# Two streams for the halves of the rows, from the first attention's last units to the second attention

**Profile.** How to read it: one execution, slowest core, us unless ns; L and a number is a source line. 1 busy time by engine, 2 the same in 40 slices (tenths; PEclk the granted TensorE clock), 3 DMA queues, 4 the chain that set the end, 5 groups by cost and what they waited for, 6 DMA issues and landing times. The chain is left out here.

```text
span 93.4 us, 2384 instructions; the slowest of 8 cores (92.4 to 93.4 us)
## 1 busy us (share of the span) xinstructions
PE 84.5 (90%) x920; PEld 75.6 (81%) x920; DVE 63.9 (68%) x179; ACT 58.6 (63%) x140; POOL 44.2 (47%) x69
## 2 busy tenths in 40 slices
PE   4967999999999989999999998999999999999910
PEld 4954978888979779878888875889999999998900
DVE  5952277899568968378993505644898878898480
ACT  2324366896537996567995644039985999997000
POOL 1899899899000403149999995230000003441330
PEclk9999999999999999999999999999999999999999
DMA  1979999998500000000000000000000000000001
GB/s 17 316 117 240 290 289 282 286 373 340 218 14 4 7 0 4 0 0 0 0 7 0 7 0 0 0 0 0 7 0 0 0 0 0 0 11 0 0 0 56
DMA packets 2671, 6.74 MB, mean 72 GB/s; under 512 B 719, under 2 KB 1616, under 8 KB 2276
## 3 DMA queue, kind: packets, MB, share of 16 engines
q1 hardware_dynamic: 2308, 6.32, 23.0%
q10 hardware_dynamic: 288, 0.19, 0.7%
q0 software_dynamic: 64, 0.08, 0.4%
HBM read 6.46 MB, written 0.13 MB: 71 GB/s over the span
## 5 line engine op out<-in xcount | busy, mean ns | idle before, releaser
L974 DVE TENSOR_REDUCE mxs<-BK 128x2 fp32r<-128x512 f32 (+1 forms) x28 | 17.7, 685 | 3.5 <-PE BK L366 2.2
L279 PE MATMUL BK<-zeros 128*128 128x256 f32 x82 | 15.6, 324 | 1.7 <-DVE zeros L1105 1.2
L785 ACT ACTIVATE P<-BK 128x512 f32<-128x512 f32 (+1 forms) x28 | 14.3, 570 | 2.5 <-PE BK L412 2.4
L279 PEld LDWEIGHTS BK<-zeros 128*128 128x128 f32 x82 | 12.5, 216 | 2.2 <-DVE zeros L1105 1.2
L806 ACT ACTIVATE P<-BK,late 128x256 f32<-128x256 f32 x32 | 12.6, 478 | 1.1 <-PE BK L520 0.9
L1092 DVE TENSOR_TENSOR stacks_sb<-P,stacks_sb 128x512 fp32r<-128x512 f32 x16 | 11.3, 718 | 1.7 <-ACT stacks_sb L812 1.4
L1220 POOL TENSOR_TENSOR w1l<-w1raw,w1h 128x1024 fp32r<-128x1024 f32 x4 | 9.4, 2371 | 3.3 <-DVE lo_q L952 3.3
L545 PE MATMUL BK<-stacks_sb,w2h 128*128 128x256 f32 x32 | 9.4, 295 | 0.2 <-DVE stacks_sb L1092 0.2
L1220 POOL TENSOR_TENSOR w2l<-w2raw,w2h 128x1024 fp32r<-128x1024 f32 x4 | 9.4, 2379 | 0.0
L391 PE MATMUL BK<-stacks_sb 32*128 32x128 f32 (+1 forms) x112 | 9.3, 282 | 0.0
L546 PE MATMUL BK<-stacks_sb,w2l 128*128 128x256 f32 x32 | 8.9, 279 | 0.0
(11 more groups left out here) (240 smaller groups left out, 209.1 us busy)
## 6 DMA issues: line engine op xcount, KB each, us to landing
w1raw<-in_w SPq DMA_DIRECT2D x2, 1024.0 KB, 11.1
w2raw<-in_w SPq DMA_DIRECT2D x1, 2048.0 KB, 18.8
late<-in_late SPq DMA_DIRECT2D x1, 472.0 KB, 6.7
wkv<-in_kv SPq DMA_DIRECT2D x1, 320.0 KB, 8.8
wqo<-in_qo SPq DMA_DIRECT2D x1, 320.0 KB, 9.8
wkv<-in_kv SPq DMA_DIRECT2D x1, 256.0 KB, 3.6
wqo<-in_qo SPq DMA_DIRECT2D x1, 256.0 KB, 6.9
cin<-in_ctx ACTq DMA_DIRECT2D x1, 128.0 KB, 3.1
```

The costliest lines, as they stand in the source:

```text
L279: pe.matmul(dst, zeros[:, 0:128], zeros[:], start=start, stop=True, skip_group_check=True)
L785: act.activation(P[:, at:at + len(ts) * w], bank(kbank(2 * n + j), 0, len(ts) * w), ACT.Exp, scale=SCALE).then_inc(s["exp_sb"], 1)
L974: dve.tensor_reduce(mxs[l][:, q, at:at + len(ts)], BK[:, QBANKS[l][n][j]].rearrange("p (h k) -> p h k", k=keys), AX, ALU.max).then_inc(s[" ...
```

**Old kernel.**

| what | value |
|---|---|
| time, median of 3 runs | 95.62 us (95.52 to 95.71) |
| span of the profiled execution, slowest core | 93.4 us (cores 92.4 to 93.4) |
| granted TensorE clock, mean of a core | 0.987 to 1.000 |
| busy share PE, DVE, ACT, POOL | 90%, 68%, 63%, 47% |
| first scores of the first attention's last two units, to their last exponential | about 20 to 24 us |
| first division to the second attention's first scores | 26.27 to 40.28 us |
| second attention, to the end of its weighing | 40.28 to 55.85 us |
| experts and end | from about 62 us |

**Reference program.**

```python
x = x + tanh(g_xattn[0]) * attention0(LN(x), ctx)      # 16 heads of 8, a fixed mask
x = x + tanh(g_ffn[0])   * mx_linear(LN(x))            # rows and weight rounded to FP6 in blocks of 32
x = x + tanh(g_xattn[1]) * attention1(LN(x), ctx, bias, key mask)   # 16 heads of 8
x = x + tanh(g_ffn[1])   * moe(LN(x))                  # 8 experts, 128 -> 512 -> 128, top 2 by router, own layer norm
```

**Modification.**

- In the first attention, the second half's rows are weighed, divided and projected between the units of the first half; the first half follows later. From there to the second attention's queries each half has its own sequence, and VectorE alternates between them.
- The FP6 quantisation of the linear layer's weight goes between the maxima of the first attention's units 0 to 3; before, it came after all of them.
- The second attention starts when the second half's queries are there. The first half's turn, projection, row products (`query_rows`) and spreading stand between its units 1 and 4; `bias_of_output(1)` stands between the two weighings of the first half.
- ScalarE's pieces of `w1h` and `w2h` are placed anew: of `w2h`, a quarter before the second attention's unit 4, six eighths between and behind the units that follow, the last of them behind `turned_on(1, 0)`. GpSimd does not wait for `lo_q` any more before `w1l`.
- The root of the layer norm behind the first attention is taken by halves, banks of PSUM are assigned anew, and several groups of dummy products go or change their place.

The core of the diff:

```diff
@@ -56,11 +56,13 @@
              (0, LEFT, (0, 1, 2, 3)), (0, RIGHT, (0, 1, 2, 3))],
          1: [(half, rg, ts) for half in (1, 0) for ts in ((0, 1), (2, 3)) for rg in (LEFT, RIGHT)]}
 
-QBANKS = {0: [(0, 1), (2, 7)] * 3, 1: [(0, 1), (2, 7), (0, 1), (2, 7), (0, 1), (2, 7), (1, 2), (7, 1)]}
-QFREE = {0: [(2 * n - 3, 2 * n - 2) for n in range(6)],
-         1: [(2 * n - 3, 2 * n - 2) for n in range(6)] + [(10, 11), (12, 13)]}
-
-WBANK = {0: {1: 0, 0: 1}, 1: {1: 0, 0: 2}}
+
+QBANKS = {0: [(0, 1), (2, 7), (0, 1), (2, 7), (0, 1), (2, 0)],
+          1: [(0, 1), (2, 7), (0, 1), (2, 0), (1, 2), (7, 1), (2, 7), (1, 2)]}
+QFREE = {0: [(2 * n - 3, 2 * n - 2) for n in range(5)] + [(7, 9)],
+         1: [(0, 0), (0, 0), (1, 2), (3, 5), (6, 7), (0, 9), (10, 11), (12, 13)]}
+
+WBANK = {0: {1: 7, 0: 1}, 1: {1: 0, 0: 2}}
 
 WIDTH = {(0, 1): 64 + 128, (0, 0): 128, (1, 1): S, (1, 0): S}
...
@@ -592,94 +601,100 @@
             pe.wait_ge(s["v0_sb"], 2)
             pe.wait_ge(s["bvT_sb"], 1)
             pe.wait_ge(s["neg_set"], 2)
-            for n in range(1, 6):
+            for n in range(1, 4):
                 scores(0, n)
 
+            row_scores(0, 4)
             pe.wait_ge(s["exp_sb"], 8)
             weigh(0, 1, 0)
             weigh(0, 1, 1).then_inc(s["weighed_ps"], 1)
-            pe.wait_ge(s["exp_sb"], 12)
-            weigh(0, 0, 0)
-            weigh(0, 0, 1).then_inc(s["weighed_ps"], 1)
+            subtract(0, 4)
             turn_weighed(0, 1)
             pe.wait_ge(s["qo0_in"], 16)
             bias_of_output(0)
-            turn_weighed(0, 0)
-
-            pe.wait_ge(s["kv1_in"], 16)
+            row_scores(0, 5)
             turn_on(0, 1)
-            project("k", 1, KMAIN[1], ctxT)
-            turn_on(0, 0)
+            subtract(0, 5, (0,))
             project_on(0, 1)
+            subtract(0, 5, (1,))
+            pe.wait_ge(s["exp_sb"], 10)
             pe.wait_ge(s["wdq_sb"], 1)
             pe.transpose(bank(4, 0, 128), wdq[:], ident).then_inc(s["wdT_ps"], 1)
-            keep_warm("on", bank(3))
-            project_on(0, 0)
+            pe.wait_ge(s["exp_sb"], 12)
             pe.wait_ge(s["biased_sb"], 1)
+            weigh(0, 0, 0)
+            weigh(0, 0, 1).then_inc(s["weighed_ps"], 1)
+
+            pe.wait_ge(s["kv1_in"], 16)
+            project("k", 1, KMAIN[1], ctxT)
+            pe.wait_ge(s["x1_sb"], 1)
             values(1)
+            turn_weighed(0, 0)
             pe.wait_ge(s["kb_row"], 1)
             pe.wait_ge(s["place_set"], 3)
             stack_rows("k", 1, (0, 1))
+            turn_on(0, 0)
             pe.wait_ge(s["wdT_sb"], 1)
-            stack_rows("k", 1, (2, 3))
+            stack_rows("k", 1, (2,))
             pe.wait_ge(s["hi_k"], 2)
             pe.matmul(KMAIN[1], neg_eye, hi["k"][:], start=False, stop=True, skip_group_check=True).then_inc(s["left_k1"], 1)
+            project_on(0, 0)
+            stack_rows("k", 1, (3,))
+            quantised(1)
+            spread_high("k", range(NT))
+            project_ffn(1)
             pe.wait_ge(s["x1_sb"], 2)
-            keep_warm("x1", MAIN)
+            query_rows(1)
             pe.wait_ge(s["lo_k"], 2)
-            spread_high("k", range(NT))
             spread_low("k", 1, range(NT))
-
-            pe.wait_ge(s["chain_step"], QUANT_STEPS + 8)
-            keep_warm("fp6", MAIN)
+            pe.wait_ge(s["x2_sb"], 1)
+            keep_warm("stats1", bank(1))
+            pe.wait_ge(s["ln_rstd"], 4)
+            keep_warm("root", bank(1))
             pe.wait_ge(s["v1_sb"], 4)
-            query_rows(1)
-            pe.wait_ge(s["chain_step"], QUANT_STEPS + 16)
-            keep_warm("fp6", bank(1))
-
-            for k, q in enumerate((1, 0)):
-                pe.wait_ge(s["xd_sb"], k + 1)
-                pe.transpose(TURNED_XD[q], xd[:, q * NB:q * NB + NB].rearrange("p n k -> p (n k)"), ident).then_inc(s["xdT_ps"], 1)
-            pe.wait_ge(s["wdT_sb"], 1)
-            pe.wait_ge(s["ks_sb"], 3)
+            turn_query(1)
             keep_warm("xd", bank(1))
-            for k, q in enumerate((1, 0)):
-                pe.wait_ge(s["xdT_sb"], k + 1)
-                pe.matmul(FFN[q], half(xdT, q), wdT[:], start=True, stop=True, skip_group_check=True).then_inc(s["ffn_ps"], 1)
-            query_rows(0)
-            keep_warm("x2", bank(1))
-            pe.wait_ge(s["x2_sb"], 1)
-            pe.wait_ge(s["qo1_in"], 16)
-            bias_of_output(1)
-            keep_warm("stats1", bank(1))
-            pe.wait_ge(s["ln_rstd"], 3)
-            keep_warm("root", bank(1))
-            turn_query(1)
-            keep_warm("turned", bank(1))
+            quantised(0)
             project_query(1)
             keep_warm("main_q", bank(1))
-            turn_query(0)
+            project_ffn(0)
             query_spread(spread_hi["q"], hi["q"], 1, "hi_q", False)
             query_spread(spread_lo["q"], lo["q"], 1, "lo_q", True)
-            project_query(0)
-            keep_warm("columns", bank(1))
             first_columns(1)
             for m in range(2):
                 for j in range(2):
                     query_score(1, 0, j, m)
             pe.wait_ge(s["ks_sb"], 3)
+            pe.wait_ge(s["x2_sb"], 2)
             scores(1, 0)
-            pe.wait_ge(s["qa_sb"], 5)
-            for n in range(1, 6):
-                scores(1, n)
+            pe.wait_ge(s["qa_sb"], 3)
+
+            scores(1, 1)
+            turn_query(0)
+            row_scores(1, 2)
+            project_query(0)
+            subtract(1, 2)
+            scores(1, 3)
+            pe.wait_ge(s["lo_q"], 3)
+            query_rows(0)
+            query_spread(spread_hi["q"], hi["q"], 0, "hi_q", False)
+            query_spread(spread_lo["q"], lo["q"], 0, "lo_q", True)
+            pe.wait_ge(s["v1_sb"], 4)
             pe.wait_ge(s["exp_sb"], 20)
             weigh(1, 1, 0).then_inc(s["weighed_first_ps"], 1)
+            pe.wait_ge(s["qa_sb"], 4)
+            for m in range(2):
+                for j in range(2):
+                    query_score(1, 4, j, m)
             weigh(1, 1, 1).then_inc(s["weighed_ps"], 1)
-            scores(1, 6)
-            scores(1, 7)
+            pe.wait_ge(s["qa_sb"], 5)
+            for n in range(4, 8):
+                scores(1, n)
             pe.wait_ge(s["exp_sb"], 24)
             weigh(1, 0, 0)
             pe.wait_ge(s["exp_sb"], 28)
+            pe.wait_ge(s["qo1_in"], 16)
+            bias_of_output(1)
             weigh(1, 0, 1).then_inc(s["weighed_ps"], 1)
             turn_weighed(1, 1)
...
+                m = E * FB * 128 // 8
+                last = act.activation(w2h[:, k * m:k * m + m], w2raw[:, k * m:k * m + m], ACT.Copy)
+                if k % 2 == 1:
+                    last.then_inc(s["w2h_sb"], 1)
+
+            def turned_quantised(q):
+                copy(half(xdT, q), TURNED_XD[q], "xdT_ps", 2 - q, "xdT_sb", scale=0.5)
 
             def relu(e):
                 for f in range(FB):
...
@@ -838,18 +863,22 @@
             act.wait_ge(s["cst_in"], 16)
             act.activation(gate[:], c("gates"), ACT.Tanh).then_inc(s["gates_sb"], 1)
             copy(bvT[:], TURNED_BV, "bvT_ps", 1, "bvT_sb")
-            for n in range(6):
+            for n in range(4):
                 exp_unit(0, n)
-                if n in (1, 2):
-                    split_high(w1h, w1raw, n - 1, "w1_in0", 16, "w1h_sb")
-            for q in (1, 0):
-                weighed(0, q)
-            for q in (1, 0):
-                turned_on(0, q)
-
+                if n == 1:
+                    split_high(w1h, w1raw, 0, "w1_in0", 16, "w1h_sb")
+            split_high(w1h, w1raw, 1, "w1_in0", 16, "w1h_sb")
+            act.activation(ffn_b[:], c("ffn_b"), ACT.Copy, scale=gate[:, 1:2]).then_inc(s["bias_sb"], 1)
+            weighed(0, 1)
+            exp_unit(0, 4)
+            turned_on(0, 1)
+            exp_unit(0, 5)
+            copy(wdT[:], bank(4, 0, 128), "wdT_ps", 1, "wdT_sb", scale=0.5)
+            weighed(0, 0)
             high_part("k", 1, KMAIN[1])
-            copy(wdT[:], bank(4, 0, 128), "wdT_ps", 1, "wdT_sb", scale=0.5)
+            turned_on(0, 0)
             split_high(w1h, w1raw, 2, "w1_in1", 16, "w1h_sb")
+            turned_quantised(1)
             act.wait_ge(s["left_k1"], 1)
             act.activation(lo["k"][:], KMAIN[1], ACT.Identity, bias=bias("k", 1)).then_inc(s["lo_k"], 1)
             act.wait_ge(s["v_ps"], 2)
@@ -859,39 +888,35 @@
                     act.activation(vst[1][:, kt, slot::2, HD * slot:HD * slot + HD],
                                    half(VALUES[1], kt).rearrange("p (h d) -> p h d", d=HD)[:, slot::2], ACT.Copy,
                                    scale=keepc[:, kt:kt + 1]).then_inc(s["v1_sb"], 1)
-            act.wait_ge(s["late_in"], 16)
-            act.activation(ffn_b[:], c("ffn_b"), ACT.Copy, scale=gate[:, 1:2]).then_inc(s["bias_sb"], 1)
+            normed_query(1)
+            turned_query(1)
+            turned_quantised(0)
+            high_query(1)
```

(182 more changed lines are left out.)

3 lines of the change are left out of this document (removed).

**After the run.** Change in run time: +21.3%.

The changed kernel took 115.6 us (median of 6 runs, 115.41 to 115.87) against 95.36 us in the same rounds: 20 us slower, ratio 1.213 (95% interval 1.206 to 1.221). Some cores lose their clock and others do not, and the slowest core sets the time. In four of the six runs, the profiled one (115.4 us) among them, one die's cores lost more of the clock than the other's, but all six lie within 0.5 us of each other; the ratio is that of the other two.

The account below looks back on a forecast made before the run. Bound taken as a dependent chain between the attentions, then TensorE in the second attention. Terms -0.5 + 1.4 + 0.3 + 1.1 gave +2.3 us; allowing for a little more chain gain, 97.6 us, range 95.2 to 99.2.

Parts of the forecast that it names:

- the right side: Whole kernel: slower at chance 0.77, faster 0.19, within 0.2% 0.04.
- filled by dummy products: Between the attentions: one dependent chain through all engines, 14.0 us, during which dummy products fill TensorE.
- Division 1.8 us earlier: First attention: the second half's division comes 1.8 us earlier, no longer waiting for the first half's last units.
- 1 to 1.5 us given back in the chain: Between the attentions: interleaved work of the other half and later operands give back 1 to 1.5 us.
- predicted 0.5: Start of the second attention: its first scores come 0.5 us earlier.
- its strongest counter-case: Chain really shortens: first scores 4 us earlier, at 36.3 us, kernel ends at about 94.4 us; faster had chance 0.19.
- 1.1 us at the root behind ScalarE's last piece: Root after the second attention: ScalarE's late w2h piece delays GpSimd's low part, so the root starts 1.1 us later.
- 1.7 us more in the second attention: Second attention: about 1.4 us of work moved into TensorE's full stretch, plus about 0.3 us for late exponentials.
- the moved products: Second attention: first half's row products (0.64 us), turn, projection and output bias, together about 1.4 us on TensorE.
- 0.3 us behind ScalarE: Second attention: four more ScalarE pieces of 0.63 us push the last exponentials past TensorE by about 0.3 us.

**Why the prediction named the right side and missed the size.**

The kernel went from 95.4 to 115.6 us. The prediction said slower, 97.6 us with a range up to 99.2, and missed the time by 18 us. The main cause is TensorE's clock. On the slowest cores it fell to half after 45 us and stayed there through the second attention; 18 products of zeros put into TensorE's waits before that, with no other work added or taken away, took the kernel from 115.6 to 105.6 us. The side was not luck: with that filling, and with the one VectorE step that GpSimd holds moved away from it, the kernel was still slower, at 100.7 us against 94.7. But only 2.3 of the 20 us were forecast, and most of the rest came by a way that the prediction does not name.

**The step that failed: the chain's dummy products were counted as filling.** The prediction said that TensorE is "filled by dummy products" between the attentions, and its sum has no term for what happens when they go: it priced the change as if TensorE would run as fast with fewer of them. The change left 13 of 32. Before, TensorE was busy 6.89 of the 7 us ahead of the second attention's first maxima; after, 5.20 of 7. Then the granted clock fell to 0.50 on six of eight cores, and 28 us of TensorE's work stood where 15.2 us had stood, 10.7 us of it by the clock (from first scores to turned rows 29.5 us on core 4, which fell, and 18.8 on core 0, which did not). With 18 products put back in, TensorE was busy 6.89 of 7 us again and no core fell there.

The Trainium skill says in "TensorE: Matmul & The Clock Gate", Part 1, that the engine's default state is the throttled one and activity releases it. By that rule, the trace agrees for the fall: the granted clock is 0.99 in the thin stretch, 0.51 behind it, and 1.00 with the gaps filled. It does not agree for the release: TensorE was then busy 28.00 of 28 us and the clock came back only at about 73 us, some 27 us after the fall, and the measurement decides. What ended the fall no run shows. Which core falls changes from run to run, and what decides it was not shown: cores 0 and 4 were equally thin, and only core 4 fell.

**A step that was missing: the early quantisation beside GpSimd.** The prediction gave the ten steps of the linear weight's quantisation no price between VectorE's maxima of the first attention. The last of them took 3.39 us instead of about 0.3, because GpSimd was making `kb_lo` (a row of 256 numbers) and then a `w1l` piece. TensorE waited 3.45 us for the maxima behind it, its clock fell there too, and the first division came 4.2 us later than before on that core (29.66 against 25.42), where the prediction had it 1.8 us earlier. The kernel before with this one part alone took 102.9 us against 95.0, an 8 us loss. With GpSimd's piece moved out of the way the step took 0.91 us, and put where GpSimd is idle, 0.28.

The wait is not all of the first fall: at 0.28 us, with no wait of TensorE over 0.3 us near it, two of eight cores still lost the clock at 21 us for some 4 us. Before, TensorE was busy 2.00 of the 2 us from 17 to 19 us; here it was busy 1.79 and 1.71 us on those two, and 1.72 on core 4, which did not fall. What thins it, and what picks the cores, was not run.

The Trainium skill, "SBUF — State Buffer", section "Who interferes with whom", says that a VectorE instruction with two SBUF inputs contends with a GpSimd instruction that reads SBUF, and that `tensor_reduce` never does. By that rule, the trace agrees: the held step reads two tiles in SBUF, and the maxima, reductions out of PSUM, took 0.68 us each beside the later `w1l` pieces, which is their mean over the whole run. A second input is not needed for a hold, though. In the kernel before with the early quantisation alone, on two of eight cores the step ahead, with one input in SBUF, was the held one (3.30 us on core 1), and the last step then took 0.29. The kernel before had a hint: a step of the same quantisation, also with one input, took 0.69 us for four numbers a partition on its slowest core and 1.40 to 1.60 on the others, where the same operation on the rows takes 0.17, and it ended at 22.9 us, together with GpSimd's piece.

**The order's own cost: right in kind, too small in one term.** With GpSimd's piece moved away, the quantisation's last step put behind the maxima and the 18 products added, a core that kept the full clock was still 4.4 us longer than before (96.9 against 92.5), where the prediction summed 2.3. The measured values below are of that core (core 4) and of the same core before.

- Division 1.8 us earlier: 1.5 measured (23.95 against 25.42).
- 1 to 1.5 us given back in the chain: 1.1 measured (15.1 against 14.0 us). The first scores came 0.3 us earlier, predicted 0.5. So its strongest counter-case, first scores 4 us earlier, did not come about either.
- 1.1 us at the root behind ScalarE's last piece: 1.3 measured, and with the piece put ahead of the turned rows the kernel took 1.2 us less. GpSimd's low part held VectorE's variance too (1.43 us against 0.17), which the prediction did not see; both ended together.
- 1.7 us more in the second attention: 3.3 measured (18.8 against 15.5 us). This term was too small by half. It priced the moved products and 0.3 us behind ScalarE. In the trace TensorE waits 0.65 us for the last exponential (ScalarE's splits from about the first scores on took 5.4 us against 2.3, five pieces' worth of 0.63 us more where the prediction counted four), and the bias, 0.6 us, comes after that wait and does not fill it. Before, the first half's spreading had filled the wait for the first unit's maxima, some 0.6 us; and unit 4's scores stand by themselves, 0.4 us, in place of being woven into the unit before. These shares are read from the trace; none but the root's piece was taken out by a run.

So of the 20.8 us on the slowest core (113.3 against 92.5), about 10.7 are the second fall of the clock, 4.4 the order, and the rest, 5.7, the hold with the first fall (the division 29.66 against 23.95).

**What to carry to other kernels.**

Products of zeros that keep TensorE busy are part of the schedule: when a change reorders or shortens the work between them, count TensorE's busy share in that stretch before and after, and fill what became thin. Before a VectorE instruction that reads SBUF is moved, look at what GpSimd does at the new place; an instruction that waits there holds all behind it, and if TensorE is behind it, the clock can go too. Put a low-priority piece into an engine's wait ahead of its last critical instruction, and not between that and the engine that waits for the piece.

**What the runs showed of the hardware that was not expected.**

- In the changed kernel a VectorE instruction waited through three GpSimd instructions in a row (0.72, 0.30 and 2.34 us), though it started 0.04 us behind the first of them. Without the third it took 0.91 us, so there only the first held it. Why it did not get its turn between the first and the third, no trace shows.
- Adding 18 products made the kernel 10 us faster (115.6 to 105.6 us). Without them a fall of the clock lasted from about 46 us almost to the end of the second attention at 74 us, although TensorE was busy 28.00 of 28 us in it.
- In one execution, cores with the same program and the same busy share ahead of it (5.16 and 5.20 of 7 us) kept and lost the clock.
